# Nine tiles in the first routing batch and four in the second of a decoder layer with top-1 experts

### What is the reference?

```python
x = layernorm(x + softmax((x @ K.T) * scale) @ V)            # 512 fixed keys
x = layernorm(x + cross_attention(x, ctx, mask))              # 16 heads of 8, rotary, 64 keys
logits = x @ router_W + router_b                              # 8 experts
top1 = argmax(softmax(logits)); gate = softmax(logits)[top1]
h = relu(x @ W1[top1] + b1[top1])                             # 128 -> 512
x = layernorm(x + gate * (h @ W2[top1] + b2[top1]))           # 512 -> 128
```

### Which lines change?

`BATCHES` is read by the pipeline's slots: the first batch is chosen and ranked in the slot whose stage c holds tile `BATCHES[0][1]`, and its pages are found in the slot after that. The first 13 tiles still make up the first two batches, so the number of early pages is as before. The ninth tile's scatter leaves the loop `for t in range(*BATCHES[1])` and joins `for t in range(6, BATCHES[0][1])`, one slot earlier.

```diff
-BATCHES = ((0, 8), (8, 13), (13, NT))
+BATCHES = ((0, 9), (9, 13), (13, NT))
```

### What did one profiled run look like?

How to read it: one execution, slowest core, us unless ns; L and a number is a source line. 1 busy time by engine, 2 the same in 40 slices (tenths; PEclk the granted TensorE clock), 3 DMA queues, 4 the chain that set the end, 5 groups by cost and what they waited for, 6 DMA issues and landing times. The chain is left out here.

```text
span 216.0 us, 6808 instructions
## 1 busy us (share of the span) xinstructions
PE 193.4 (90%) x2173; PEld 140.1 (65%) x2173; DVE 174.9 (81%) x599; ACT 116.1 (54%) x331; POOL 102.1 (47%) x173
## 2 busy tenths in 40 slices
PE   4878899999999999999999989986699999999920
PEld 1353477577568568568567567553348999999910
DVE  3336898898898898888999997899648999999950
ACT  2224565565565565565565644520139888888710
POOL 1034333663563464474363578737405354445560
PEclk9999999999999999999999996997859999999995
DMA  6632655454454686630321010101121133311000
GB/s 204 233 97 73 160 186 135 141 149 143 136 162 127 160 245 165 157 101 24 97 55 49 0 40 25 42 28 40 43 56 40 51 90 92 79 39 33 23 15 0
DMA packets 22594, 20.18 MB, mean 93 GB/s; under 512 B 4103, under 2 KB 17420, under 8 KB 22560
## 3 DMA queue, kind: packets, MB, share of 16 engines
q1 hardware_dynamic: 21024, 17.24, 28.8%
q0 software_dynamic: 1248, 2.12, 3.0%
q10 hardware_dynamic: 288, 0.39, 0.5%
HBM read 16.10 MB, written 4.10 MB: 94 GB/s over the span
## 5 line engine op out<-in xcount | busy, mean ns | idle before, releaser
L1419 POOL DMA_INDIRECT out<-res,xs x23 | 22.3, 970 | 22.2 <-DVE res L1310 21.9
L1331 POOL TENSOR_SCALAR ve<-mv 128x1 f32<-128x1 f32 x32 | 6.1, 191 | 53.6 <-DVE mv L974 34.9
L955 DVE TENSOR_REDUCE sc_max<-ps_sc 128x16 f32<-128x1024 f32 x16 | 19.6, 1223 | 11.5 <-PE ps_sc L433 11.4
L726 PE MATMUL ps_sc<-w_sb,ht_sb 128*128 x184 | 24.5, 276 | 0.2 <-issue 0.2
L1412 POOL DMA_INDIRECT pages<-x,place_i x16 | 16.3, 1016 | 16.3 <-DVE place_i L1183 12.6
L809 ACT ACTIVATE kbd<-qkt,cst 128x128 f32<-128x128 f32 x64 | 20.4, 390 | 5.6 <-POOL qkt L1401 5.3
L780 ACT ACTIVATE pbt<-ps_bt 128x512 f32<-128x512 f32 x32 | 17.5, 595 | 10.3 <-PE ps_bt L470 10.3
L433 PE MATMUL ps_sc<-kbd,qkt 32*64 32x256 f32 x256 | 21.1, 400 | 1.9 <-ACT kbd L809 1.4
L726 PEld LDWEIGHTS ps_sc<-w_sb,ht_sb 128*128 128x128 f32 x184 | 22.4, 192 | 0.6 <-issue 0.6
L787 ACT ACTIVATE p_sb<-s_sb,s_nmax 128x512 f32<-128x512 f32 x16 | 11.5, 721 | 17.1 <-DVE s_nmax L938 17.1
L513 PE MATMUL ps_s<-kt_sb,xt 128*128 128x512 f32 x32 | 18.7, 668 | 1.4 <-DMA xt<-in_x_t 1.4
(11 more groups left out here) (178 smaller groups left out, 461.4 us busy)
## 6 DMA issues: line engine op xcount, KB each, us to landing
x_and_scale<-in_x_and_scale SPq DMA_DIRECT2D x15, 320.0 KB, 3.5
near_sb<-in_w SPq DMA_DIRECT2D x8, 256.0 KB, 2.5
w_sb<-in_w SPq DMA_DIRECT2D x8, 256.0 KB, 4.3
pages<-blank SPq DMA_DIRECT2D x23, 65.0 KB, 3.3
xs<-pages SPq DMA_DIRECT2D x23, 65.0 KB, 1.9
xt<-in_x_t SPq DMA_DIRECT2D x16, 64.0 KB, 3.2
ct<-in_ctx_t SPq DMA_DIRECT2D x16, 64.0 KB, 2.0
mk<-in_mask SPq DMA_DIRECT2D x16, 64.0 KB, 1.9
```

Source lines behind the costliest of these rows:

```text
L726: mm = nc.tensor.matmul(ps_y[y.place % 2], ht_sb[y.place % 2][:, f * P:(f + 1) * P], w2_sb[:, bass.ds(expert * (FB * D) + f * D, D)], star ...
L955: nc.vector.tensor_reduce(sc_max[:, :], ps_sc[:, :].rearrange("p (h k) -> p h k", k=S), AX.X, ALU.max).then_inc(scmax_ready, 1)
L1419: pool.indirect_dma_start(out, bass.IndirectOffsetOnAxis(xs[done.index][:, D:D + 1].bitcast(U32), 0), res[done.place][:, :], None, bounds_ ...
```

### How fast was the old version?

| what | value |
|---|---|
| time, median of 3 (lowest to highest) | 218.24 us (218.07 to 218.71) |
| the profiled execution: own time, span | 217.82 us, 216.0 us |
| mean granted clock of TensorE | 0.954 |
| TensorE matmuls busy | 193.4 us (90%) |
| VectorE busy | 174.9 us (81%) |
| ScalarE busy | 116.1 us (54%) |
| GpSimd busy | 102.1 us (47%) |
| indirect scatters into the pages, 16 | 16.3 us, 1016 ns each |

### What did the forecast say?

TensorE was taken to pace ordinary slots, while routing on VectorE already fills slot 15. From 218.24 us, -0.56 + 1.28 + 0.1 = +0.8 us gave 219.0 us, range 218.3 to 219.9 us.

### What happened to the run time?

New time over old: 1.0086, so slower.

The changed kernel takes 219.54 us in the median of 13 runs (217.35 to 221.61); beside it the kernel before took 218.07 us (216.20 to 222.04, 13 runs). The ratio is 1.0086, with a 95% interval of 1.0048 to 1.0124: slower by 0.86%, some 1.9 us. Medians here are of all runs; the ratios leave out runs more than 1.5% above the fastest of their kernel, so where a kernel's runs scatter the two need not agree. Both kernels scatter by 4 us and more from run to run, many times what the change moves inside the trace. The profiled execution of the changed kernel took 218.37 us, span 216.5 us, at a mean granted clock of 0.974; VectorE was busy 175.4 us (174.9 before).

What follows compares the result with a forecast made beforehand.

Steps and rivals of the forecast that it cites:

- TensorE paces an ordinary slot, VectorE has about a microsecond to spare: Ordinary pipeline slots: VectorE idles 0.97 us before the row maxima, so about one microsecond of routing there is free.
- Slot 13 gives back 0.56 us at most: Slot 13 loses the 1.53 us choosing of experts; only the part above 0.97 us of slack returns, 0.56 us.
- Slot 14 stays: Slot 14 loses the page arithmetic, 1.56 us, and gains the choosing of experts: no difference.
- Slot 15 pays 1.28 us, and the width 0.1 us: Slot 15 gains 1.56 us of page arithmetic against 0.28 us idle; the ninth tile widens some ten operations, 0.1 us.
- The moved scatter costs and gives nothing: GpSimd's moved scatter, 0.97 us and 0.30 us of issue, fits slot 17's idle time, leaving slot 18 four scatters.
- The six early pages might gate the experts, for 217.8 us: Other side: early pages' loads wait for the 13th scatter, 1.27 us earlier, gating the experts: 217.8 us; no separate chance.
- The sum as a forecast of the time: Whole kernel: the slots' sum, +0.8 us, taken as the change in time, giving 219.0 us.

### Why was the prediction half right, and where its sum failed?

The prediction was +0.8 us, 219.0 us. Its sum goes by slots, the steps of the software pipeline, read from one reciprocal on VectorE to the next: -0.56 us in slot 13, which loses the choosing of experts, nothing in slot 14, +1.28 us in slot 15, which gains the page arithmetic, and +0.1 us for the ninth tile's width. The first measurement was 219.54 us and a ratio of 1.0086 (1.0048 to 1.0124), or 1.9 us. The time lies within the predicted 218.3 to 219.9 us, the direction was right, and the change is more than twice what was forecast.

**The main cause.** The page arithmetic of the first batch, 1.58 us on VectorE, moved into slot 15, where VectorE has next to no idle time. That slot grew from 8.74 to 9.99 us, 1.25 us. Of this slot 13 gave 0.79 us back. Moving the work one slot later with the old batch sizes gave the same slots to 0.11 us in the sum, 34.16 us for slots 12 to 15 against 34.27 us with the change and 33.83 us before. This shows 0.44 us. It does not show 1.9 us.

**TensorE paces an ordinary slot, VectorE has about a microsecond to spare.** Right. The wait ahead of the row maxima was 0.97 us before, and 0.60 us came back in slot 13 as soon as the choosing had left it.

**Slot 13 gives back 0.56 us at most.** Wrong in size, a term of the sum that was too small: it gave back 0.79 us, and 0.78 us were lost again when the choosing was put back beside the change. The estimate took the slack of an ordinary slot, 0.97 us. But VectorE began this slot 0.45 us after it had begun the operation ahead, where 0.10 us is usual (103.05 and 102.60 us, 94.75 and 94.65 us). The profile shows 0.27 us of it as idle time and no wait. These 0.35 us had already used part of the slack, and 0.60 us were left. By the prediction's own subtraction 1.53 - 0.60 = 0.93 us would come back; 0.09 us of it is an overlap, as the choosing's last operation still ran until 106.61 us when the maxima began at 106.52 us. From the slot's first operation to the maxima took 3.47 us before and 2.63 us after, 0.84 us less, and the rest of the slot took 0.05 us more. In a kernel where the late start was absent, slots 12 and 13 were 0.38 us shorter with the same work.

**Slot 14 stays.** Right: 8.41 and 8.40 us.

**Slot 15 pays 1.28 us, and the width 0.1 us.** Right to 0.1 us: 1.25 us with the width in it, 1.17 us with the old batch sizes (9.91 - 8.74). The width alone is 0.11 us over slots 12 to 15. The prediction counted the 0.28 us of idle time that slot 15 had. It did not count that finding the rows, right behind the page arithmetic now, took 1.22 us in place of 1.40 us with the same sizes, of which 0.17 us is one operation (0.34 us before, 0.17 us after). Why that operation was longer before is not shown.

**The moved scatter costs and gives nothing.** It bore out as far as it can be seen. The last scatter of slot 17, the one that moved there, ended at 146.10 us, and GpSimd's next root began right behind it, with VectorE asking for its result only at 147.75 us. With the scatter put back to its old slot the kernel took 218.49 us, a ratio of 1.0034 (0.9984 to 1.0083), not told apart from the change.

**The six early pages might gate the experts, for 217.8 us.** They did not. The 13th scatter ended 22.20 us behind the start of slot 16 after the change and 23.41 us before, 1.21 us earlier in place of the 1.27 us counted. But nobody waited for it: TensorE began the first page right behind the last ranking, at 159.93 us before and 160.94 us after, with no wait for its load.

**The sum as a forecast of the time.** This is the step that failed: the prediction took the sum of the slots for the change of the time and put all that comes behind slot 15 at nothing, TensorE's clock with it, without a reason. By the traces the sum should have been about +0.45 us, so the prediction was too high for what the change does in these slots and too low for what was first measured. The loss does go on behind them. From the start of slot 12 to the four matmuls that keep TensorE busy ahead of the last ranking took 61.37 us before and 61.91 and 61.95 us in two executions of the changed kernel, 0.54 and 0.58 us more. From the seventh page's first matmul to the end it was 44.9 to 45.1 us in each of the eight traces of the kernel before, the changed kernel and its variants, so the experts add nothing.

What moves the time by more than the change lies around these stretches. Where slot 12 starts, before anything has changed, ranged from 94.75 to 97.44 us, in part by waits for loads. The four keep-busy matmuls, which stand on the way to the last pages, took 1.96 us at a granted clock of 1.00 in both executions of the changed kernel and 3.76 us at 0.50 in the kernel before; with the work moved one slot later and the old batch sizes they took 3.76 us too. Slot 16 took 7.25 to 7.52 us in six of the traces and 8.51 and 8.53 us in the two others, whose clock was 0.50 from 133 to 137 us.

The first ratio of 1.0086 did not repeat. The same changed kernel, run again 12 times beside 23 runs of the kernel before, had a ratio of 1.0030 (0.9983 to 1.0077), and its median was 0.75 us above. In means over all runs the two measurements are +1.6 us and +0.5 us. Their intervals overlap, and the second agrees with what the slots show. The mean granted clock was 0.963 over the changed kernel's 13 runs of the first measurement and 0.970 over the 12 of the second. A straight line through 35 runs of the kernel before gives 0.9 us for 0.01 of clock, and one through the 13 gives 1.1 us. So 0.6 to 0.8 us of the first 1.6 us are the clock's by estimate, if the kernel before had 0.970 beside it, as it had in 35 and in 23 later runs; its clocks in the first measurement are not on record.

**What stays open.** Whether the change costs anything beyond the 0.44 us of slots 12 to 15 and the 0.1 us that the traces add up to the last ranking. The first interval, from 1.0 to 2.7 us, says yes; no trace shows where, and the second measurement does not need it. Open too is why the clock of the runs was low in the first measurement. That TensorE's longer gaps in slot 15 lower it was tried and found no support: with the gaps filled by idle matmuls the kernel took 218.00 us and the mean clock was 0.970, against 218.16 us and 0.970 with them open. It is not excluded. Of the kernels with the longer gaps four sets of runs, 49 in all, had 0.963 to 0.964, and two, 24 in all, had 0.970 to 0.971.

### What carries over to other kernels?

In a software pipeline, price a piece of work by the slack of the slot that it leaves and the slot that it enters, and read that slack in those slots themselves: an ordinary slot's 0.97 us was 0.60 us in the one that mattered. Work that depends on the last tile's result cannot be batched one tile later without moving everything behind it one slot later, and the last full slots have the least room. Where runs scatter by 4 us, compare the lengths of slots between traces. Here slots 12 to 15 repeated to 0.02 us where their work was the same, but for one kernel that lacked a late start; slot 16, where the clock falls in most traces, varied by more than 1 us. And take a ratio with its interval as what it is: the same kernel gave 1.0086 and 1.0030.

### What did the runs show of the hardware?

- VectorE began slot 13 late by 0.27 us, with "issue" as the only reason given, in seven of the eight traces. In the eighth, which has nine more operations in slot 15 and one more clearing of a tile at the start, it did not (102.92 us, no idle). What causes it was not tried.
- The granted clock of one kernel's runs ranged from 0.952 to 0.980, and the run at the low end took 221.12 us against 217.35 us at the high end (13 runs of the changed kernel). In the stretch from 129 to 170 us, the windows of the kernel before and then of the second execution of the changed kernel (busy time by engine, then granted clock, DMA share, GB/s) show 0.83 and 0.92:

```profile
129.00:170.00 41.00, 35.84 (x349) 24.23 (x350) 32.82 (x137) 17.26 (x50) 21.59 (x28) 0.83 0.12 36
```

```profile
129.00:170.00 41.00, 34.64 (x358) 23.94 (x358) 34.88 (x143) 18.61 (x54) 22.29 (x30) 0.92 0.13 39
```

The Trainium skill, TensorE: Matmul & The Clock Gate, Part 1 ("What's actually happening"), says of the warm-up that "it's run-variable": one kernel began with 6, 11 or 14 slow matmuls. The runs here agree in kind, in the middle of a kernel: the same eight transposes took 1.77 us and 1.92 us in two executions of the changed kernel, and 1.95 us in the kernel before.
